# Attention value sums: the leftover keys of four heads as four products of 32 columns instead of one of 128

**Profile.** How to read it: one execution, slowest core, us unless ns; L and a number is a source line. 1 busy time by engine, 2 the same in 40 slices (tenths; PEclk the granted TensorE clock), 3 DMA queues, 4 the chain that set the end, 5 groups by cost and what they waited for, 6 DMA issues and landing times.

```text
span 448.7 us, 8743 instructions
## 1 busy us (share of the span) xinstructions
PE 398.8 (89%) x2766; PEld 331.8 (74%) x2767; DVE 275.3 (61%) x644; ACT 237.9 (53%) x442; POOL 203.4 (45%) x185
## 2 busy tenths in 40 slices
PE   5888798999999998667899999999999999999950
PEld 2656566768668665526799999999999889999940
DVE  2786948465486757985966656644468865744320
ACT  1697647456455664433657456444557745644410
POOL 4857567371623323123235354555443664542230
PEclk9896998999999999959999999999999999999995
DMA  7405552434610110674545534543227733232221
GB/s 243 133 1 124 123 124 74 97 87 84 169 29 27 54 49 28 231 213 152 219 122 138 140 56 118 156 61 49 44 46 226 227 49 50 35 59 24 25 30 12
DMA packets 25303, 44.09 MB, mean 98 GB/s; under 512 B 6416, under 2 KB 19856, under 8 KB 22608
## 3 DMA queue, kind: packets, MB, share of 16 engines
q0 software_dynamic: 8320, 14.99, 18.8%
q1 hardware_dynamic: 13440, 25.79, 18.3%
q10 hardware_dynamic: 3504, 2.83, 2.0%
HBM read 30.73 MB, written 12.86 MB: 97 GB/s over the span
## 4 chain that ended last, share of the span: by engine, by line
PE 65%; DMA 8%; DVE 8%; ACT 6%; issue 5%; POOL 1%; SPq 0%; ACTq 0%; POOLq 0%; DVEq 0%
PE ps_s L1878 20%; PE ps_t L1895 14%; PE ps_t L1898 7%; DMA result<-big,rowtok 4%; DMA big<-rows,gtok 3%; PE ps_s L1518 2%; PE ps_t L1568 2%; PE ps_a L1593 2%; PE ps_a L1591 2%; PE ps_c L1860 2%; PE ps_c L1593 2%; PE ps_c L1478 2%; PE ps_t L1565 2%; PE ps_c L1591 2%; DMA KB<-qd 1%
## 5 line engine op out<-in xcount | busy, mean ns | idle before, releaser
L1878 PE MATMUL ps_s<-xgT,KB 128*128 128x256 f32 x912 | 110.8, 280 | 3.0 <-DVE xgT L1389 3.0
L623 POOL DMA_INDIRECT result<-big,rowtok x38 | 63.5, 1671 | 109.9 <-DMA result<-big,rowtok 69.0
L1878 PEld LDWEIGHTS ps_s<-xgT,KB 128*128 128x128 f32 x912 | 108.6, 188 | 4.2 <-DVE xgT L1389 1.7
L1031 DVE TENSOR_REDUCE mx<-ps_s 128x4 f32<-128x616 f32 x64 | 49.1, 797 | 31.9 <-PE ps_s L1518 31.8
L591 POOL DMA_INDIRECT big<-rows,gtok x38 | 46.9, 1233 | 31.9 <-DVE gtok L1346 12.4
L1895 PE MATMUL ps_t<-KB,HTb 128*128 x160 | 56.9, 397 | 0.0
L688 ACT ACTIVATE big<-ps_t 128x512 f32<-128x512 f32 x80 | 45.3, 592 | 21.5 <-PE ps_t L1568 19.0
L915 ACT ACTIVATE big<-ps_t,wrow 128x256 f32<-128x256 f32 x38 | 18.1, 476 | 65.8 <-PE ps_t L1898 61.1
L1895 PE MATMUL ps_t<-KB 128*128 x144 | 51.7, 401 | 0.0
L1405 DVE TENSOR_TENSOR HTb<-big,HTb 128x512 fp32r<-128x512 f32 x40 | 27.7, 693 | 31.8 <-ACT big L907 31.6
L907 ACT ACTIVATE big<-ps_s 128x512 f32<-128x512 f32 x76 | 45.4, 597 | 0.0
(11 more groups left out here) (244 smaller groups left out, 712.9 us busy)
## 6 DMA issues: line engine op xcount, KB each, us to landing
VP<-in_wexp SPq DMA_DIRECT2D x8, 1024.0 KB
big<-in_wexp SPq DMA_DIRECT2D x8, 1024.0 KB, 5.1
qd<-big SPq DMA_DIRECT2D x24, 128.0 KB, 2.3
KB<-qd POOLq DMA_DIRECT2D x6, 512.0 KB, 5.6
result<-x SPq DMA_DIRECT2D x8, 256.0 KB, 3.3
rows<-xn SPq DMA_DIRECT2D x8, 256.0 KB, 2.9
KB<-qd POOLq DMA_DIRECT2D x6, 256.0 KB, 6.2
XS<-in_x ACTq DMA_DIRECT2D x1, 1024.0 KB, 5.5
```

The costliest lines, as they stand in the source:

```text
L623: pool.indirect_dma_start(out, bass.IndirectOffsetOnAxis(rowtok[:, u, h:h + 1], 0), ys[:, 2 * (u % 2) + h, :], None, compute_op=ALU.add).t ...
L1031: dve.tensor_reduce(mx[:, i, :, 2 * k:2 * k + 2].rearrange("p a b -> p b a"), ps_s[n % 2][:, :, 0:2 * KEYS].rearrange("p b (h k) -> p b h ...
L1878: last = mm(ps_s[j // 4][:, j // 2 % 2, (j % 2) * PAIR:(j % 2 + 1) * PAIR], w1[:, w, k, j * P:(j + 1) * P], xgT[:, u % 2, a, k, :], start= ...
```

**Starting point.**

- times of three executions: 449.61, 449.81, 455.3 us (median 449.81)
- span of the profiled execution (no other time is listed for it): 448.7 us
- mean granted TensorE clock: 0.961
- TensorE busy: 398.8 us, 89%
- chain that ended last: TensorE: 65%
- 110 to 130 us: TensorE, VectorE, ScalarE busy: 18.71, 12.91, 11.26 of 20.00 us, clock 1.00
- L1591 (the leftover keys), in records: x64
- L1593 (the first 128 keys), in records: x256

**Computes.**

```python
x = x + xattn(layernorm(x), ctx, ctx, Wq, bq, Wk, bk, Wv, bv, Wo, bo)
x = x + ffn(layernorm(x), router_w, w1, w2)

def xattn(query, key, value, ...):
    q, k, v = (einsum('bsd,hdk->bhsk', t, W) + b for each)
    attn = softmax(einsum('bhqk,bhsk->bhqs', q, k) / sqrt(16))
    heads = einsum('bhqs,bhsk->bhqk', attn, v)
    return concat(heads) @ Wo + bo
```

**Modification.** The product over the last 26 keys of four heads is issued as four products, each with one 32-column block of `V_rest` on the stationary side, the same moving tile, and its result on the block's own 32 partitions of the bank. The four products over the first 128 keys are unchanged.

```diff
                 for k in ks:
                     q = 2 * n + k
-                    mm(bank[:, k, :], V_rest[:, b, q, :], PTr[:, q, :], start=True, stop=True, skip_group_check=True)
+                    for j in range(4):
+                        mm(bank[32 * j:32 * j + 32, k, :], V_rest[:, b, q, 32 * j:32 * j + 32], PTr[:, q, :],
+                           start=True, stop=True, skip_group_check=True)
                     for j in range(4):
                         last = mm(bank[32 * j:32 * j + 32, k, :], V_main[:, b, 4 * q + j, :], PTm[:, 4 * q + j, :],
                                   start=False, stop=True, skip_group_check=True)
```

**Predicted.** The prediction took TensorE to bound the kernel in attention, through an unbroken chain of value sums. Saving 15 x 0.34 = 5.1 us, of which 4.6 us was expected to show, gave 445.2 us, range 443.6 to 447.6.

**Outcome.** Run time stayed within half a per cent, down by 0.46%.

| | before | changed |
|---|---|---|
| median | 449.24 us (22 executions) | 447.76 us (22 executions) |
| ratio | | 0.9954, 95% interval 0.9934 to 0.9974 |
| profiled execution: time, span | span 448.7 us | 451.16 us, span 449.3 us |
| mean granted TensorE clock of that execution | 0.961 | 0.947 |

The account below looks back on a forecast made before the run.

Parts of the forecast that it names:

- Four narrow leftover products run side by side: Value sums in attention: four narrow products stream as fast as one full-width product, 0.43 us, adding no streaming time.
- the danger that it named: Value sums: the four new products do not run side by side, 32 groups pay about 1.3 us more each; slower over 2%: 0.04.
- An exit: Value sums: going from narrow products to a full-width one (or the next scores) costs 0.20 us extra.
- an entry: Value sums: going from a full-width product to narrow ones costs 0.14 us extra, 0.57 us instead of 0.43 us.
- Fifteen places: Attention: twelve calls hold two groups together, the last step saves three pairs; 15 x 0.34 = 5.1 us saved.
- a tenth or two: Attention: a few steps end in ScalarE or VectorE work, which may keep this share of 5.1 us; 4.6 us expected.
- everything behind the value sums comes forward with them: Value transposes, normalising, output projection and routing follow from the value sums, so shorter sums should bring the end forward.
- the sum: Whole kernel: 15 exit-and-entry pairs of 0.34 us give 5.1 us; 4.6 us, 1% of the time, expected.

**Why the forecast had the mechanism right and the size too large.**

The main cause of the measured gain is that TensorE, between the two groups of a call, no longer goes from 32-column products to a full-width one and back. A call of value sums with two groups of four heads took 2.20 us to the next scores before and takes 1.87 us after; with full-width leftover products issued ahead of all narrow ones it also took 1.86 us, and the kernel then had the changed kernel's time (447.81 us, ratio 0.9953, against 447.76 us, ratio 0.9954), though that order leaves the leftover keys of one group in each call out of the sums. With a small full-width product put between the groups again, three quarters of the gain of each place were gone (0.25 of 0.34 us), and at equal clock the kernel lay 1.3 us under the one before, where the changed kernel lies 4.2 us under it.

- *Four narrow leftover products run side by side and cost no more than one full-width product.* Right. Four narrow products (eight records in the trace) take 0.43 us in the changed kernel, as one full-width product (two records) did. The forecast read this from an unbroken run of narrow products at the start of the kernel, 0.44 us for eight; the danger that it named, 40 us from products that run one by one, did not occur.
- *An exit costs 0.20 us and an entry 0.14 us, and one of each falls away.* Right: 0.33 us a call. The trace points to a reason, that the weights of the other layout are not loaded ahead: the weight loads stand still for 0.33 and 0.41 us at the changes, and not at all within the run of narrow products. The full-width load takes 189 ns, near the 0.20 us of the exit; the narrow one 108 ns, under the 0.14 us of the entry; and where a full-width product with a load of 96 ns was put in, the exit with the product itself was 0.11 us. That the price of a change is the load of the new weights is argued from these sizes; no run varied the load alone. The Trainium skill, page "TensorEngine Tiling (Array Packing)", section Key Properties, says that changing the tiling mode drains TensorE; the standstills of 0.33 and 0.41 us agree.
- *Fifteen places where two groups follow each other, 5.1 us, all on the chain; a tenth or two kept back by ScalarE and VectorE.* Nearly right. Set beside an execution of the changed kernel whose granted clock was full (2.4 GHz) all through attention, the time from the first value sums of one step to those of the next shows it: the middle steps shrank by 0.67 to 0.70 us (two places each, 18.16 to 17.46 us in one of them) and the two steps with one place by 0.35 us; the last four groups in a row shrank from 4.74 to 3.63 us. The first step kept only 0.20 of its 0.68 us, for there the chain runs over VectorE, whose stretch took 11.42 us before (63.65 to 75.07 us) and 11.89 us after (61.28 to 73.17 us). Adding all, 4.8 us; the middle step that held a half-clock stretch before is counted with the 0.70 us of its neighbours. The forecast also took it that everything behind the value sums comes forward with them. That held less well: after the value sums this execution took 1.25 us longer than the profiled one of the kernel before, 0.7 us of it at one gather of token rows between routing and the experts' products (5.20 for 4.51 us), and why that gather was longer stays open. At equal mean clock the whole kernel gained 4.2 us (3.7 to 4.7); the forecast was 4.6 us.
- *The step that failed: the sum took the granted clock as given.* It added up pieces of the chain at full clock and left out that the mean clock can differ between executions and kernels. The forecast was 445.2 us and the median 447.76 us, 0.2 us above the forecast's range; as a gain, 4.6 us were forecast and the comparison, the first of three series, gave 2.1 us, and the size of the saving explains only 0.4 us of the difference (4.6 against 4.2 us at equal clock). The other 2.1 us would be a mean clock lower by 0.0065 at 3.25 us for each 0.01. In that first series the changed kernel's mean clock was 0.954, but none is recorded for the kernel before, so there it is inferred. In two further series it was 0.961 and 0.953, against 0.958 and 0.960 of the kernel before beside it, with gains of 1.2% and 0.8%. Over 46 executions of each kernel the changed one lies 0.0032 lower, which takes back 1.0 us by the 3.25 us that 0.01 of mean clock is worth. At half clock the same eight records take 0.85 us instead of 0.43 us. The Trainium skill, page "TensorE: Matmul & The Clock Gate", Part 1, says that the clock has two levels, set by how busy the engine has lately been; the 0.85 and 0.43 us show the two levels. What sets them no run here shows: from 130 to 150 us TensorE was busy 19.08 us before at a granted clock of 1.00, and 19.13 us after at 0.83.

What stays open is whether the change itself lowers the clock. An execution under a mean clock of 0.9525 came 19 times in 46 with the change and 3 times in 46 without, and 4 times in 12 with full-width products issued first, but only once in 12 with the small full-width product between the groups, and 2, 7 and 10 times in the changed kernel's series of 12, 12 and 22. That would fit the shorter steps (the same waits after less work) better than the narrow products, but it is not shown: the series of the changed kernel differ among themselves more than the kernels do (mean clocks 0.954, 0.961 and 0.953), and no run held the waits fixed.

**What to carry to other kernels.**

Where full-width and narrow float32 products alternate, count the changes between them: each pair of changes cost 0.34 us here, as much as 80% of a product's own 0.43 us, and can be saved by keeping products of one layout together or by giving all of them the same layout. Read the steady cost of a layout from an unbroken run of it elsewhere in the same trace, not from a short group between two changes. And before a gain of 1% is read from one comparison, set executions of equal granted clock beside each other: here three series of the same two kernels gave 0.5, 1.2 and 0.8%.

**What the runs showed of the hardware.**

Executions of one and the same kernel spread by 11 us (441.1 to 452.53 us for the changed one, over three series), and the mean granted clock, 0.945 to 0.971, goes with most of it. A full-width bfloat16 product of eight columns between narrow float32 ones cost 0.11 us with its exit, about half of the 0.20 us that a full-width float32 product pays for the exit alone.
